# Folding two scan states on eight 64x32 matmul tiles instead of two 128x64 ones

**Trace summary.** The page is one execution under the profiler, slowest core; times in us unless marked ns, Lnnn a source line. Parts: engine busy times, 40 slices in busy tenths (PEclk is TensorE's granted clock), DMA queues, the critical chain, the costliest instruction groups (busy, mean ns, idle before and its releaser), DMA issues.

```text
span 22503.9 us, 334261 instructions
## 1 busy us (share of the span) xinstructions
PE 18818.0 (84%) x100834; PEld 6890.1 (31%) x100834; DVE 19251.1 (86%) x17938; ACT 15624.5 (69%) x21098; POOL 6356.1 (28%) x3909
## 2 busy tenths in 40 slices
PE   5888888888888888888888888888888888888887
PEld 1333333333333333333333333333333333333332
DVE  4888888888888888888888888888888888888887
ACT  3767777777677677776776777767767767777674
POOL 1222222222222222222222222222222222222222
PEclk8889898898898998988988889889889898898898
DMA  5555555555555555555555555545555555555552
GB/s 144 143 135 140 140 138 139 135 144 137 132 142 138 137 142 135 143 138 134 140 141 133 140 136 141 140 133 143 138 133 143 139 139 141 134 142 136 134 141 75
DMA packets 1418366, 3083.16 MB, mean 137 GB/s; under 512 B 207812, under 2 KB 786696, under 8 KB 1407859
## 3 DMA queue, kind: packets, MB, share of 16 engines
q1 hardware_dynamic: 1372146, 2992.85, 51.6%
q10 hardware_dynamic: 44032, 64.26, 1.1%
HBM read 2796.25 MB, written 221.51 MB: 134 GB/s over the span
## 4 chain that ended last, share of the span: by engine, by line
issue 67%; POOL 15%; PE 8%; DVE 5%; ACT 4%; DMA 1%; POOLq 0%; ACTq 0%; SPq 0%; DVEq 0%
POOL drive L1576 13%; PE bank L575 3%; DVE state L1381 3%; PE state_sum L575 2%; PE pair L575 2%; POOL taps L1563 2%; ACT work L920 1%; DVE drive L1237 1%; PE scan_sum L575 1%; ACT L920 0%; ACT decay_even L920 0%; DVE work L1237 0%; ACT du L920 0%; DVE prod L1237 0%; ACT decay L920 0%
## 5 line engine op out<-in xcount | busy, mean ns | idle before, releaser
L1576 POOL TENSOR_TENSOR drive<-du,Bb 128x784 f32<-128x784 f32 x3072 | 5689.7, 1852 | 15638.6 <-DVE drive L1237 15638.6
L575 PE MATMUL state_sum<-state,fold 128*64 128x392 f32 x24576 | 5610.5, 585 | 1052.4 <-DVE state L1381 1029.9
L1381 DVE TENSOR_TENSOR_SCAN state<-decay_even,drive 128x784 f32<-128x784 f32 x3072 | 5500.2, 1790 | 128.4 <-ACT decay_even L920 17.6
L1381 DVE TENSOR_TENSOR_SCAN state<-decay,drive 128x784 f32<-128x784 f32 x3072 | 5473.3, 1782 | 0.2 <-POOL drive L1576 0.2
L920 ACT ACTIVATE decay_even<-delta,alog 128x784 f32<-128x784 f32 x3072 | 2821.6, 918 | 3240.8 <-DVE state L1381 3224.0
L1237 DVE TENSOR_TENSOR prod<-state_sum,Cb 128x784 f32<-128x784 f32 x3072 | 2950.6, 960 | 1906.4 <-PE state_sum L575 1902.4
L575 PE MATMUL scan_sum<-prod,fold 128*64 128x392 f32 x12288 | 2990.4, 568 | 1500.0 <-DVE prod L1237 1493.9
L575 PEld LDWEIGHTS state_sum<-state,fold 128*64 128x64 f32 x24576 | 1706.4, 154 | 4427.8 <-issue 2288.4
L575 PE MATMUL bank<-rep,taps 120*32 120x392 f32 x30720 | 2973.9, 514 | 96.1 <-ACT image L920 33.8
L920 ACT ACTIVATE decay<-delta,alog 128x784 f32<-128x784 f32 x3072 | 2890.3, 941 | 115.6 <-issue 72.7
L1237 DVE TENSOR_TENSOR drive<-du,Bb 128x784 f32<-128x784 f32 x3072 | 2943.0, 958 | 18.9 <-DVE work L1237 11.9
(11 more groups left out here) (169 smaller groups left out, 17504.8 us busy)
## 6 DMA issues: line engine op xcount, KB each, us to landing
Bb<-bc_rows SPq DMA_DIRECT2D x3072, 392.0 KB, 4.4
rep<-expanded_images SPq DMA_DIRECT2D x3840, 168.0 KB
Cb<-bc_rows SPq DMA_DIRECT2D x3072, 196.0 KB, 3.6
expanded_images<-image SPq DMA_DIRECT2D x1152, 112.0 KB, 2.5
rep<-conv_in_images SPq DMA_DIRECT2D x1152, 112.0 KB, 3.9
dwo<-in_pww SPq DMA_DIRECT2D x65, 1152.0 KB, 7.3
conv_in_images<-image SPq DMA_DIRECT2D x384, 112.0 KB, 3.2
xc<-xc ACTq DMA_DIRECT2D x384, 98.0 KB, 2.6
```

What stands on the lines that cost most here:

```text
L575: return pe.matmul(out, lhsT, rhs, start=start, stop=stop)
L1381: v.tensor_tensor_scan(state[:, j % STATES, :], DP[:, 0:L] if j % 2 == 0 else decay[:, j // 2 % DECAYS, :], drive[:, j % 2, :], 0.0, ALU.m ...
L1576: pool.tensor_tensor(drive[:, j % 2, :], du[:, 2 * s + r, :], Bb[:, b % BSLOTS, :], ALU.mult).then_inc(drive_r.sem, 1)
```

**Timings so far.**

| | us | share of the span |
|---|---|---|
| time (median of three) | 22498.1 | |
| span of the profiled execution | 22503.9 | |
| VectorE (DVE) busy | 19251.1 | 86% |
| TensorE (PE) busy | 18818.0 | 84% |
| ScalarE (ACT) busy | 15624.5 | 69% |
| GpSimd (POOL) busy | 6356.1 | 28% |
| mean granted TensorE clock | 0.894 of full | |

**Computes.**

```python
def step(h, inps):
    u_t, dt, B_t, C_t = inps
    dA = jnp.exp(dt[:, :, None] * A)
    h = dA * h + (dt * u_t)[:, :, None] * B_t[:, None, :]
    y = jnp.einsum('bdn,bn->bd', h, C_t) + Dv * u_t
    return (h, y)
...
y = _selective_scan(xl, delta, A, Bm, Cm, Dp)
...
y1 = y[:, 0]; y2 = y[:, 1]                              # forward
y3 = y[:, 2][:, :, ::-1, ::-1]; y4 = y[:, 3][:, :, ::-1, ::-1]   # reversed
yh = jnp.transpose(y1 + y2 + y3 + y4, (0, 2, 3, 1))
```

**Change tried.** The 128 partitions of a scan are ordered channel half (32 channels), direction, channel, where they were direction, channel. The fold of a pair is eight matmuls of 64 rows x 32 columns (row group = channel half, column group = position half and state) where it was four of 128 x 64, and each channel half goes to a PSUM bank of its own. `S` then has position half, state, channel on its partitions, so `Cb` needs 392 positions where it had 784 and is read for both banks. The sum into `Y` is four matmuls of 64 x 32 where it was two of 128 x 64. The depthwise convolution's output is written to the partitions in quarters (four activations of 32 partitions and four copies, where there were two of 64), and the host's parameter layouts follow.

```diff
@@ -270,7 +271,7 @@
         delta = sb("delta", [128, NK, L])
         du = sb("du", [128, NK, L])
         Bb = sb("Bb", [128, BSLOTS, L])
-        Cb = sb("Cb", [128, SLOTS, L])
+        Cb = sb("Cb", [128, SLOTS, HALF])
         drive = sb("drive", [128, 2, L])
         decay = sb("decay", [128, DECAYS, L])
         state = sb("state", [128, STATES, L])
@@ -452,11 +453,15 @@
 
             def pair_rows(i, q):
 
-                return [row(i, NS + 2 * (q % (NS // 2)) + e, 64) for e in range(2)]
+                n = 1 + NS + 2 * (q % (NS // 2))
+                halves = [slice(h * HALF, (h + 1) * HALF) for h in range(2)]
+                rows = [bc_dram[i, n:n + 2, cols] if isinstance(i, int) else
+                        bc_dram[bass.ds(i, 1), n:n + 2, cols].rearrange("b e l -> (b e) l") for cols in halves]
+                return [t.unsqueeze(1).to_broadcast([2, 32, HALF]) for t in rows]
 
             def load_c(q, pair):
-                for e, src in enumerate(pair):
-                    sp.dma_start(Cb[64 * e:64 * e + 64, q % SLOTS, :], src).then_inc(c_ld[q % SLOTS].sem, 16)
+                for h, src in enumerate(pair):
+                    sp.dma_start(Cb[64 * h:64 * h + 64, q % SLOTS, :], src).then_inc(c_ld[q % SLOTS].sem, 16)
 
             def inputs(i, ahead):
                 yield 0.0
@@ -669,7 +674,8 @@
                     for dx in range(3):
                         for a in range(4):
                             src = rep[0:96, s % 2, a, :].rearrange("p (y x) -> p y x", x=PW)[:, :, dx + 1:dx + 1 + HW]
-                            last = mm(P[32 * a:32 * a + 32, 0:HALF], wt3[:, 2 * s + a % 2, dx, :], src, start=dx == 0, stop=dx == 2)
+                            n = 2 * (a % 2) + a // 2
+                            last = mm(P[32 * n:32 * n + 32, 0:HALF], wt3[:, 2 * s + a % 2, dx, :], src, start=dx == 0, stop=dx == 2)
                     last.then_inc(bank_filled.sem, 1)
                 yield AT["dbl",]
                 pe.wait_ge(bank_read.sem, bank(span, "dbl") - 1)
@@ -699,10 +705,14 @@
                     pe.wait_ge(state_r.sem, state_r.at(i, 2 * p + 2))
                     if p >= 1 or later(i):
                         pe.wait_ge(prod_r.sem, prod_r.at(i, p))
-                    for h in range(2):
-                        for e in range(2):
-                            j = 2 * p + e
-                            last = mm(S[64 * e:64 * e + 64, 512 * h:512 * h + HALF], fold[:, :], half(state[:, j % STATES, :], h))
+                    alone()
+                    for e in range(2):
+                        j = 2 * p + e
+                        for h in range(2):
+                            n = 2 * h + e
+                            for g in range(2):
+                                rows = slice(64 * g, 64 * g + 64)
+                                last = mm(S[32 * n:32 * n + 32, 512 * g:512 * g + HALF], eye32[rows, :], half(state[rows, j % STATES, :], h))
                     last.then_inc(folded.sem, 1)
                     go_on(between, 2 * p + 2)
                 go_on(between, END)
@@ -717,9 +727,13 @@
                     for h in range(2):
                         mm(Y[64 * h:64 * h + 64, 0:HALF], skip[:, s, :], half(xc[s], h), True, False)
                 pe.wait_ge(prod_r.sem, prod_r.at(i, p + 1))
-                term = prod[:, p % PRODS, :] if r == 0 else prod[:, p % PRODS, ::-1]
-                for h in range(2):
-                    last = mm(Y[64 * h:64 * h + 64, 0:HALF], fold[:, :], half(term, h), False, p % GROUP == GROUP - 1)
+                alone()
+                for g in range(2):
+                    for h in range(2):
+                        rows = slice(64 * h, 64 * h + 64)
+                        term = half(prod[rows, p % PRODS, :], g)
+                        n = 2 * (h if r == 0 else 1 - h) + g
+                        last = mm(Y[32 * n:32 * n + 32, 0:HALF], eye32[rows, :], term if r == 0 else term[:, ::-1], False, p % GROUP == GROUP - 1)
                 last.then_inc(summed.sem, 1)
 
             def over_channels(out, t):
@@ -1005,13 +1019,13 @@
                     act.wait_ge(bank_filled.sem, bank(span, "conv3", s))
                     if later(i):
                         act.wait_ge(summed.sem, summed.at(i - 1, GROUP * s + 1))
-                    for h in range(2):
-                        rows, cols = slice(64 * h, 64 * h + 64), slice(HALF * h, HALF * h + HALF)
+                    quarters = [(slice(32 * n, 32 * n + 32), slice(32 * (n ^ 1), 32 * (n ^ 1) + 32), slice(HALF * (n % 2), HALF * (n % 2) + HALF))
+                                for n in range(4)]
+                    for rows, _, cols in quarters:
                         last = ac(xc[s][rows, cols], P[rows, 0:HALF], ACT.Silu, bias=b3[rows, s:s + 1])
                     last.then_inc(bank_read.sem, 1)
                     act.wait_ge(bank_read.sem, bank(span, "conv3", s))
-                    for h in range(2):
-                        rows, other, cols = slice(64 * h, 64 * h + 64), slice(64 - 64 * h, 128 - 64 * h), slice(HALF * h, HALF * h + HALF)
+                    for rows, other, cols in quarters:
                         act.dma_start(xc[s][other, cols], xc[s][rows, cols]).then_inc(xc_in.sem, 16)
                 yield READ_AT["dbl",]
                 act.wait_ge(bank_filled.sem, bank(span, "dbl"))
@@ -1360,7 +1374,7 @@
                     v.wait_ge(folded.sem, folded.at(i, p + 1))
                     if p >= PRODS or later(i):
                         v.wait_ge(summed.sem, summed.at(i, p - PRODS + 1))
-                    tt(two(prod[:, p % PRODS, :]), banks(S), two(Cb[:, q % SLOTS, :]), ALU.mult).then_inc(prod_r.sem, 1)
+                    tt(two(prod[:, p % PRODS, :]), banks(S), Cb[:, q % SLOTS, :].unsqueeze(1).to_broadcast([128, 2, HALF]), ALU.mult).then_inc(prod_r.sem, 1)
 
                 def driving(j):
                     s, m, r = PAIRS[j // 2]
@@ -1620,8 +1634,8 @@
     w3 = f["L1_conv_w_dw"].reshape(S3 * 2, 32, 3, 3)
     one = np.eye(32, dtype=bool)[None, :, None, None, :]
     a["wt3"] = np.where(one, w3.transpose(2, 1, 0, 3)[:, :, :, :, None], 0).reshape(96, S3 * 2, 3, 32)
-    a["b3"] = f["L1_conv_b_dw"][third]
-    rows = np.array([[(2 * (m % 2) + p // 64) * D2 + 64 * (m // 2) + p % 64 for m in range(NK)] for p in range(128)])
+    a["b3"] = f["L1_conv_b_dw"][np.array([[64 * s + 32 * (p // 64) + p % 32 for s in range(S3)] for p in range(128)])]
+    rows = np.array([[(2 * (m % 2) + p // 32 % 2) * D2 + 64 * (m // 2) + 32 * (p // 64) + p % 32 for m in range(NK)] for p in range(128)])
     a["alog"], a["wx"] = f["L1_conv_A_log"][rows], f["L1_conv_W_x"][rows]
     a["wdl"], a["bdl"] = f["L1_conv_W_delta"][:, rows].transpose(0, 2, 1), f["L1_conv_b_delta"][rows]
     a["dpr"] = f["L1_conv_Dp"][rows].reshape(128, S3, 2)
@@ -1644,7 +1658,8 @@
     a["wff"], a["bff"] = f["L3_attn_Wff"], f["L3_attn_bff"][None]
 
     a["ident"] = np.eye(128)
-    a["fold"] = np.concatenate([np.eye(64)] * 2)
+    a["fold"] = np.repeat(np.eye(64).reshape(2, 32, 64), 2, axis=0).reshape(128, 64)
+    a["eye32"] = np.concatenate([np.eye(32)] * 4)
     heads = np.arange(C) // 16
     a["mask"] = (heads[:, None] == heads[None]) * 16 ** -0.5
     groups = np.arange(C) // 3
```

More of the change, by code:

```diff
@@ L185, in build @@
         fold = sb("fold", [128, 64])
+        eye32 = sb("eye32", [128, 32])
         mask = sb("mask", [C, C])
@@ L315, in build @@
         g_in, g_rs, g_pw, g_sh, xn1_r = sig("group_stats"), sig("group_rstd"), sig("group_power"), sig("group_shift"), sig("xn1_ready")
-        xc_in, bc_st = sig("conv_out_copied", 32 * S3), sig("bc_stored", 32)
+        xc_in, bc_st = sig("conv_out_copied", 64 * S3), sig("bc_stored", 32)
         dl_e, dl_l, dl_r, du_r = sig("delta_exp", NK), sig("delta_log", NK), sig("delta_ready", NK), sig("du_ready", NK)
@@ L351, in bc @@
             return ap.partition_broadcast(p)
-        for dst, name in ((ident, "ident"), (fold, "fold"), (mask, "mask"), (group, "group"), (cosm, "cosm"), (sinm, "sinm"),
+        for dst, name in ((ident, "ident"), (fold, "fold"), (eye32, "eye32"), (mask, "mask"), (group, "group"), (cosm, "cosm"), (sinm, "sinm"),
                           (expT, "expT"), (seT1, "seT1"), (seT2, "seT2"), (rT1, "rT1"), (rT2, "rT2"), (cmask, "cmask"),
```

**Predicted.** VectorE (86% busy) and TensorE (84%) were taken to share the bound. 22498 us - 760 (fold waits) - 150 (tail waits) + 100 (activations) gave about 21690 us, range 21150 to 22350 us.

**Outcome.** The edit cost 0.66% of the run time.

The changed kernel takes 22640.14 us (median of four runs) against 22497.58 us (four runs) for the kernel before: ratio 1.0066, 95% interval 1.0047 to 1.0084. It is 0.66% slower, where 21690 us were forecast.

A forecast was written before the change was run, and what follows sets the result against it.

The forecast's parts named there:

- The fold in one turn: TensorE's fold per pair: eight matmuls take one turn, 0.88 us instead of 1.54 at full clock, about 0.75 us less per pair.
- The sum stays one turn: TensorE's sum of prod stays one turn, 2990.4 us; strongest rival: its matmuls take turns, 0.66 us more, about 23300 us.
- Two more activations are some 100 us: Convolution output on ScalarE: two more activations per convolution third add some 100 us on the path, by estimate.
- The clock: Milder rival: TensorE, idle more often, is granted the low clock more often, giving back a third of the gain.
- VectorE's waits for the fold fall by 760 us: VectorE's waits before the product with C: about 0.6 us less in each of 1265 waits, 760 us.
- The 150 us hoped for from the tail's matmuls: VectorE's waits for the tail's matmuls: shorter TensorE queues give some 150 us of 483.3 us.
- The new reads of C change nothing on the path: Loads of C: halved traffic and the broadcast read change nothing on the path, 0 us in the sum.

**Why the prediction was wrong.**

The forecast was 21690 us, 3.6% faster; the kernel became 0.66% slower. The main cause of the loss is what the new order of the 128 partitions does to the depthwise convolution's output: written in four activations of 32 partitions and four copies (the quarters) instead of two and two (the halves), it costs 480 us. With the halves put back alone, the changed kernel took 22159.94 us instead of 22640.14 us, and with the quarters alone the old kernel took 22942.48 us, 432 us more than its 22509.94 us. The forecast had 100 us for this. The other part of the miss is the gain: without the quarters the forecast's sum would be 21590 us, and 22159.94 us were measured, 570 us more. What the runs show of these 570 us stands below: a lower clock in three places, and small waits that are new or longer.

- **The fold in one turn: right.** The forecast said that the fold's eight 64x32 matmuls run together, where four of 128x64 took two turns, and save about 0.75 us in each pair. The fold went from 1.83 to 1.08 us in the mean, and at full clock from 1537 to 889 ns. The Trainium skill, "TensorEngine Tiling (Array Packing)", section "Tiling Modes", says that different tiles can load weights and multiply in parallel. The trace agrees: 889 ns for eight, against 879 ns for the two matmuls of the old sum.
- **The sum stays one turn: right.** The four matmuls that add the two states of `prod`, from two row groups into one PSUM bank, take 862 ns at full clock, where two took 879 ns. The Trainium skill, "TensorEngine Tiling (Array Packing)", section "Restrictions and Gotchas", says that different row tiles cannot use one bank at once. Here the four write different sets of 32 partitions of that bank and do run together, and the measurement decides.
- **Two more activations are some 100 us: this term failed, and it turned the sign.** The 100 us were an estimate worked out from no row, and it counted activations only. Measured, the activations are 197 us, and the two extra copies, which it left out, 283 us (with two copies but four activations the kernel took 22357.41 us). ScalarE is busy for only 70% of the span, but it does its work in order: each further copy holds it for 0.87 us, and behind the copies stand the decays and the next emptying of the one `bank` that the convolution's matmuls write. Those matmuls wait for it, and behind them, in TensorE's queue, stand the tail's matmuls and the fold that VectorE needs. In one such place TensorE stood idle for 6.99 us instead of 3.21 us, and VectorE for 7.91 us instead of 5.56 us. The average load hid it.
- **The clock: named, but sized at nothing in the sum.** The forecast had the low clock only as a mild rival that would give back a third of the gain. The granted share fell from 0.894 to 0.841 because TensorE had 2288 us less to do: with the halves back it was 0.851, and with the fold then issued twice everywhere it rose to 0.900. The levels are 1.2 and 2.4 GHz. The Trainium skill, "TensorE: Matmul & The Clock Gate", section "What's actually happening", says that the throttled state is the default and that activity releases it. The trace agrees: 0.900 with the fold doubled against 0.851 without, for the same tiles. The loss comes where a stretch with idle TensorE is followed by one that TensorE limits: with the halves back, pairs 3, 20 and 34 (of a sample's 48 pairs of states, counted from 0) still took 1.21, 0.53 and 1.03 us longer than before the change, 2.77 x 64 = 177 us. That the lower clock costs time was shown by adding useless folds ahead of such stretches: ratio 0.9811 to the kernel before instead of 0.9842, some 70 us, at clock 0.871. Inside the trace without them, pair 3 takes 7.31 us in the twenty samples with the highest clock in it (0.78) and 11.93 us in the twenty with the lowest (0.50).
- **VectorE's waits for the fold fall by 760 us: too high, this term failed too.** The rough size was fair by the old trace: taking at most 0.75 us off each wait gives some 800 us. But without the quarters the wait went from 1902.4 to 1427.1 us only, 475 us, because in the three pairs just named the wait for the fold grew where it was to shrink (1.95 to 3.15, 1.64 to 2.17 and 1.14 to 2.19 us, each measured at the product that ends the pair). With the 0.75 us that each was to lose, that is some 320 of the 325 us that are missing. The 150 us hoped for from the tail's matmuls did not come either: that wait was 483.3 us before and 528.4 us with the halves.
- **The new reads of C change nothing on the path: not so.** VectorE, which never waited for a load of C before, did so for 56.7 us with the halves and for 62.5 us with the quarters. Two more small waits grew with the halves, one before its drive from 4.4 to 58.1 us and one for ScalarE from 4.8 to 47.9 us. What brings these three was not tried. With the same loads and every fold issued twice the wait for C is only 5.1 us.
- **The balance.** Without the quarters the change gives 350 us (22159.94 against 22509.94 us) where 910 us were forecast, with them it loses 142 us. The kernel with the halves leaves out the reordering of the channels that the scan needs, so it prices the quarters and is no kernel to use. Either miss alone would have left a gain.

**What to carry to other kernels.**

A new layout is paid where the data is written into it: price every instruction that the layout splits, the issue of its DMAs too, by the in-order queue that it stands in and by who waits behind it there, not by the engine's mean load. Work taken off TensorE can come back as a lower granted clock in the next stretch that TensorE limits; look for idle stretches just ahead of such places before booking the gain. Compare two traces by their position in the period: here 48 pairs showed gains of up to 1.2 us, losses of up to 3 us and 18 pairs that did not move, where the total shows only 0.66% more.

**What the runs showed of the hardware that was not expected.**

- The kernel that issued 832 more folds, with results that were already there, was 0.3% faster (0.9811 against 0.9842 of the kernel before), at a granted clock of 0.871 instead of 0.851.
- One more copy from ScalarE's queue costs that engine about 0.87 us (558.8 - 224.8 us of waiting behind the copies, for 384 of them; 0.76 us in the kernel before), though one issue is shown as 0.61 us at the median.
- A semaphore increment between TensorE's wait and its first matmul moves the start from 54 to 147 ns after the event; 22479.36 us against 22490.04 us shows that this can cost nothing in the end, here with a granted clock of 0.901 instead of about 0.893.
- An activation of 32 partitions x 392 elements takes 579 ns, one of 64 partitions 583 ns: splitting by partitions doubles the time.
